# First message-passing layer: the last group's edges in four tiles instead of eight, and TensorE's far flag read ahead of the weights

## The chip, the cores and the metric

The kernel runs on one core of a Trainium2 chip. The metric is device time in microseconds of one execution, the median of several runs. Names of engines: TensorE (PE, with its weight loads as PEld), VectorE (DVE), ScalarE (ACT), GpSimd (POOL) and SyncE (SP).

## The reference

Two graph layers on 12,500 nodes with 32 features and 200,000 edges, which are sorted by target node. The first layer weighs each edge's source row with a matrix that a small network makes from the edge's features; the second only sums source rows.

```python
h = jnp.maximum(_layernorm(x, axis=-1), 0.0)
# first layer
h1 = jax.nn.relu(edge_feat @ W1 + b1)
w = (h1 @ W2 + b2).reshape(e, 4, MUL, MUL)
s_e, v_e = s[src], v[src]
m0 = ALPHA * (einsum('ei,eio->eo', s_e * sh0[:, None], w_000) + C110 * einsum('eim,em,eio->eo', v_e, sh1, w_110))
m1 = ALPHA * (einsum('ei,em,eio->eom', s_e, sh1, w_011) + einsum('eim,eio->eom', v_e * sh0[:, None, None], w_101))
x = x + segment_sum([m0, m1], dst) + self_products(s, v)
# second layer
h = jnp.maximum(_layernorm(x, axis=-1), 0.0)
x = x + (1.0 + eps) * h + segment_sum(h[src], dst)
```

## The kernel before

The edges are cut into 196 groups of 1024 (98 pairs of two groups, j = 0 and 1); a group is 8 tiles of 128 edges, edge e of a group lying in partition e // 8 and tile e % 8. 200,000 edges fill 195 groups and 320 edges of the last one; the other 704 places of it are padding, spread over all eight tiles. Everything is ordered by hand with semaphores; each engine runs its own program, most of it in a loop over pairs with some pairs ahead of the loop and behind it written out.

A group of the first layer goes through these steps:

- SyncE (`loads`, L382) brings its indices, its edge features and its spherical values.
- GpSimd (`gather`, L497) issues eight indirect gathers (L502), one for each tile, from the node table into one of two buffers. It does this in a loop over the pairs 1 to 97 (L510), and ahead of a group waits until VectorE has used up the rows of the group before the last.
- TensorE makes the hidden product (`hidden`, L828, matmul L837), ScalarE its relu (L595), TensorE the weights of the edges (`weights`, L853, matmul L865) in two halves of four tiles.
- ScalarE makes the one-hot matrix of the targets (`one_hot`: L603 for each tile, L608 for all) and scales the vector part of the rows (`scaled`, L618, for each tile). Its loop ends with the last pair (L662).
- VectorE (`messages`, L1183) scales rows (L1193 to L1202), multiplies weights with rows in two halves (L1210, L1218, L1225), sums the products (L1236, L1240), and joins them to the messages (L1248, L1256). Between L1248 and L1256 it adds the window sum of the group before to the accumulator (L1178). For that it reads a "far" flag and the window's base into registers (L1128, L1173).
- TensorE multiplies messages with the one-hot matrix (`window_sums`, L774), after the weights of the next group, since a group's trip on TensorE (`trip`, L869) holds weights(g), hidden(g + 1) and the window sum of group g - 1. The window sum waits for the messages and for the one-hot matrix; then the flag is loaded into a register (L749), and a block for targets outside the window (L751) is left out when it is 0.

In between, from pair 2 on, the engines make part of the second layer's count matrices: VectorE's keys (L1313, L1321), TensorE's products (L849), ScalarE's copies (L630, twelve a pair), and a large store by SyncE once in a pair (`pre_out`, L407).

After the last group TensorE sums its window, VectorE adds it, and TensorE transposes the accumulator (L784), in seven steps. Each step passes through VectorE (L1368, L1373, L1378 and others), ScalarE and GpSimd, and then the second layer begins; VectorE's first centering (L1378) also waits for the last of SyncE's large stores.

Of the kernel before, what the change touches and what calls it, by code (L numbers as in the profile page):

```python
# [35 lines left out]
P = 128  # L36
# [10 lines left out]
EDGES = GROUPS * GROUP  # L47
PAIRS = GROUPS // 2
# [36 lines left out]
HALVES = [(0, GATHERED // 2), (GATHERED // 2, GATHERED)]  # L85

# [16 lines left out]
def build(nc, x, src, src_gathered, dst_gathered, src_counted, dst_counted, dst_groups, dst_tiles, edge_t, sh, w1, b1, w2, b2, si0, si1, eps, out):  # L103
# [6 lines left out]
    with ctx:  # L110
# [250 lines left out]
        def _(sp):  # L361
# [64 lines left out]
            for u in range(2):  # L426
                sp.wait_ge(s_z[0][u], 16 * TILES * PAIRS)
                sp.dma_start(idx[u][:, 0:GATHERED], src_gathered[u, :, :]).then_inc(s_idx[1][u], 16)
# [34 lines left out]
        def _(pool):  # L463
# [33 lines left out]
            def gather(k, table_dram, z, i, j):  # L497
# [3 lines left out]
                for t in range(TILES):  # L501
# [65 lines left out]
        def _(act):  # L567
# [30 lines left out]
            def one_hot(g, j):  # L598
# [3 lines left out]
                for t in range(TILES):  # L602
# [4 lines left out]
                act.wait_ge(s_distance, TILES * (g + 1))  # L607
                act.activation(onehot[j][:, :, :], distance[:, :, :], ACT.Relu, bias=1.0,  # L608
                               scale=-1.0).then_inc(s_onehot[0], 1)

            def scaled(g, i, j):

                act.wait_ge(s_z[0][j], 16 * TILES * (i + 1))
# [3 lines left out]
                for t in range(TILES):  # L617
# [127 lines left out]
        def _(pe):  # L745
            def far_sums(k, i, j, rows, group):


                flag = pe.value_load(table[0:1, i, FAR_COL + 2 * k + j:FAR_COL + 2 * k + j + 1],  # L749
                                     min_val=0, max_val=1)  # L750
                with pe.If(flag):  # L751
# [7 lines left out]
                    with pe.Fori(0, SLOTS) as w:  # L759
                        pe.wait_ge(s_far_onehot[k], done + w + 1)  # L760
                        pe.wait_ge(s_far_acc[k], done + w + 1)
                        tiles = TILES if k == 0 else CTILES if j else GATHERED
# [7 lines left out]
            def window_sums(k, rows, onehot):  # L770

                tiles = GATHERED if k else TILES
# [96 lines left out]
            def trip(i, u):  # L869
# [3 lines left out]
                for j in range(2):  # L873
                    g = 2 * i + j
                    weights(i, u, j, isinstance(i, int) and g == 0)
# [4 lines left out]
                    if not (isinstance(i, int) and g == 0):  # L880
                        pe.wait_ge(s_msg, g)
                        pe.wait_ge(s_onehot[0], g)
                        far_sums(0, i if j else i - 1, 1 - j, msg[1 - j], g - 1)
                        if not (isinstance(i, int) and g == 1):
                            pe.wait_ge(s_acc[0], g - 1)
                        window_sums(0, msg[1 - j], onehot[1 - j])
# [14 lines left out]
            far_sums(0, PAIRS - 1, 1, msg[1], GROUPS - 1)  # L901
            pe.wait_ge(s_acc[0], GROUPS - 1)
            window_sums(0, msg[1], onehot[1])
# [39 lines left out]
            def second_layer(i, n, u):  # L943
# [3 lines left out]
                for k in range(len(online_tiles(i))):  # L947
# [15 lines left out]
                    if k == WINDOWS_AT:  # L963
# [8 lines left out]
                        with pe.If(flag):  # L972
                            far_sums(1, i, 0, z_split[u], 2 * i)
# [633 lines left out]
```

## Time and profile before

| | us |
|---|---|
| median of 3 runs | 3064.09 (3063.85 to 3064.63) |
| the profiled execution | 3064.34 |
| its span | 3062.5 |
| busy: PE / PEld / DVE / ACT / POOL | 2495.1 / 1895.1 / 2628.3 / 2472.0 / 2169.6 |
| first gather of the first layer (L502), start | 33.0 |
| last gather of the first layer, start | 2070.5 |
| first transpose of the accumulator (L784) | 2089.53 |

Times in a timeline are microseconds from the start of the span. A row of a timeline gives start, duration, engine, line, operation, what is written and read, and in brackets the idle time of the engine ahead of it with what ended that. In the view of waits a row gives the engine and line that waited, the one that released it, the microseconds in total, how often, and the longest.

### The profile page before, as it was taken

What the parts mean: (1) busy time and instruction counts of PE and PEld (TensorE: products, weight loads), DVE (VectorE), ACT (ScalarE), POOL (GpSimd) and SP (SyncE); (2) the same over time, 40 slices, a digit from 0 to 9 for tenths busy, and PEclk for the clock granted to TensorE, in tenths of its full rate; (3) what the DMA queues carried; (4) which work ended last, traced back from release to release, by engine and by line L of the source; (5) the groups of instructions that cost most, each with busy time, mean ns of one, the idle gap of its engine ahead of it and who ended that gap; (6) DMA issues with size and microseconds to landing.
All of it is one profiled execution on the core that took longest, in us unless ns stands there. A gap on an engine that the chain in (4) does not pass through costs nothing.

```text
span 3062.5 us, 82152 instructions
## 1 busy us (share of the span) xinstructions
PE 2495.1 (81%) x21537; PEld 1895.1 (62%) x21538; DVE 2628.3 (86%) x5053; ACT 2472.0 (81%) x5725; POOL 2169.6 (71%) x2192
## 2 busy tenths in 40 slices
PE   4777777777777777777777777774999999999998
PEld 3555555555555555555555555553888888888887
DVE  7999999999999999999999999997666666666665
ACT  4688888888888888888888888884877777777774
POOL 7677777777777777777777777774666666666663
PEclk9999999999999999999999999996999999999999
DMA  3122232222222232222222222222444444444443
GB/s 106 56 75 92 90 92 74 92 90 84 83 91 92 74 92 90 82 85 91 90 76 92 90 77 89 90 87 62 143 146 145 158 144 144 158 144 146 158 143 109
DMA packets 199464, 315.53 MB, mean 103 GB/s; under 512 B 112415, under 2 KB 173088, under 8 KB 174496
## 3 DMA queue, kind: packets, MB, share of 16 engines
q1 hardware_dynamic: 130434, 274.78, 25.4%
q0 software_dynamic: 68992, 40.28, 7.2%
q8 instruction: 19, 0.31, 0.0%
q14 instruction: 19, 0.16, 0.0%
HBM read 192.45 MB, written 122.41 MB: 103 GB/s over the span
## 4 chain that ended last, share of the span: by engine, by line
PE 39%; POOL 20%; issue 15%; DVE 11%; ACT 6%; DMA 6%; DVEq 1%; ACTq 0%; POOLq 0%; SPq 0%
POOL z_split L502 19%; PE last_bank L922 15%; PE banks L955 10%; PE banks L865 7%; DMA z_split<-table,idx 5%; DVE space_edges L1225 4%; ACT space_keys L618 4%; DVE space_edges L1218 2%; ACT space_nodes L725 2%; PE banks L837 2%; PE win_bank L774 2%; PE banks L849 1%; DVE h_split L1321 1%; DVE space_edges L1210 1%; PE win_bank L940 1%
## 5 line engine op out<-in xcount | busy, mean ns | idle before, releaser
L502 POOL DMA_INDIRECT z_split<-table,idx x1568 | 1523.9, 972 | 514.7 <-issue 471.6
L865 PE MATMUL banks<-w_sb,space_edges 128*128 128x256 f32 x3136 | 772.2, 390 | 169.0 <-DVE space_edges L1225 163.9
L549 POOL DMA_INDIRECT z_split<-table,idx x588 | 602.4, 1024 | 298.8 <-issue 146.5
L865 PEld LDWEIGHTS banks<-w_sb,space_edges 128*128 128x128 f32 x3136 | 585.7, 193 | 323.3 <-ACT space_edges L595 110.3
L774 PE MATMUL win_bank<-onehot,space_keys 128*32 128x128 f32 x3136 | 381.4, 275 | 306.3 <-issue 293.7
L774 PEld LDWEIGHTS win_bank<-onehot,space_keys 128*32 128x32 f32 x3136 | 328.3, 110 | 384.7 <-issue 383.7
L603 ACT ACTIVATE space_edges<-neg_iota,neg_loc 128x128 f32<-128x128 f32 x1568 | 477.7, 395 | 0.6 <-DVE fallback_rows L1119 0.6
L1236 DVE TENSOR_REDUCE space_keys<-space_edges 128x256 f32<-128x2048 f32 x196 | 446.1, 2276 | 0.0
L725 ACT ACTIVATE space_edges<-banks 128x1188 bf16<-128x1188 f32 x298 | 340.9, 1163 | 119.9 <-PE banks L955 119.8
L630 ACT ACTIVATE space_nodes<-banks 128x396 bf16<-128x396 f32 x576 | 285.1, 495 | 176.5 <-PE banks L849 171.5
L618 ACT ACTIVATE space_keys<-z_split,sh 128x24 f32<-128x24 f32 x1568 | 342.8, 302 | 96.0 <-DMA z_split<-table,idx 94.4
L725 ACT ACTIVATE space_nodes<-banks 128x1188 bf16<-128x1188 f32 x298 | 340.9, 1163 | 92.8 <-PE banks L955 92.8
L955 PE MATMUL banks<-space_keys,is_part 128*128 128x396 bf16 x1788 | 385.7, 333 | 35.3 <-DVE space_keys L1456 18.6
L1218 DVE TENSOR_TENSOR space_edges<-banks,space_keys 128x768 f32<-128x768 f32 x392 | 372.6, 951 | 33.9 <-ACT space_keys L618 31.4
L1454 DVE TENSOR_SCALAR is_part<-iota_part,src_part 128x128 bf16<-128x128 f16 x598 | 170.0, 284 | 230.8 <-PE banks L955 191.1
L1456 DVE TENSOR_SCALAR space_keys<-iota_key,key 128x1188 bf16<-128x1188 f16 x598 | 334.7, 560 | 0.0
L922 PEld LDWEIGHTS last_bank<-space_edges,h_split 128*96 128x96 bf16 x4802 | 288.6, 121 | 29.3
L922 PEld LDWEIGHTS last_bank<-space_nodes,h_split 128*96 128x96 bf16 x4802 | 287.4, 121 | 28.8 <-ACT space_nodes L725 0.6
L922 PE MATMUL last_bank<-space_edges,h_split 128*96 128x120 bf16 x4802 | 294.3, 214 | 0.0
L922 PE MATMUL last_bank<-space_nodes,h_split 128*96 128x120 bf16 x4802 | 293.1, 214 | 0.4 <-ACT counted_t L707 0.4
L630 ACT ACTIVATE space_nodes<-last_bank 128x396 bf16<-128x396 f32 x576 | 284.4, 494 | 0.0
L595 ACT ACTIVATE space_edges<-banks,b_sb 64x512 f32<-64x512 f32 x392 | 265.5, 677 | 12.5 <-PE banks L837 5.9
(140 smaller groups left out, 3185.7 us busy)
## 6 DMA issues: line engine op xcount, KB each, us to landing
pre_table<-space_nodes SPq DMA_DIRECT2D x96, 1188.0 KB
space_edges<-pre_table SPq DMA_DIRECT2D x48, 1188.0 KB
space_nodes<-pre_table SPq DMA_DIRECT2D x48, 1188.0 KB
z_split<-table,idx POOLq DMA_INDIRECT x2156
space_keys<-in_edge_t SPq DMA_DIRECT2D x196, 128.0 KB
idx<-in_src SPq DMA_DIRECT2D x196, 4.0 KB
sh<-in_sh SPq DMA_DIRECT2D x196, 16.0 KB
table<-h_split SPq DMA_DIRECT2D x5, 384.0 KB, 2.3
```

Of the source, the lines that this page charges most:

```text
L502: pool.indirect_dma_start(out=z[j][:, t, :], out_offset=None, in_=table_dram, in_offset=bass.IndirectOffsetOnAxis(ap=idx[j][:, t:t + 1], a ...
L549: pool.indirect_dma_start(out=z_split[u][:, t, :], out_offset=None, in_=table_2, in_offset=bass.IndirectOffsetOnAxis(ap=idx[u][:, t:t + 1] ...
L603: act.activation(distance[:, t, :], neg_iota[:, :], ACT.Abs, scale=-1.0, bias=neg_loc[:, bass.ds(g * TILES + t, 1)]).then_inc(s_distance, 1)
L618: act.activation(z_v[:, t // 4, :, t % 4, :], z[j][:, t, 0:3 * MUL].rearrange("p (m i) -> p m i", m=3), ACT.Copy, scale=sh_sb[j][:, t, 0:1 ...
L630: act.activation(staged[u][:, t, b * BANK_KEYS:(b + 1) * BANK_KEYS], pre_ps[(ROUNDS * u + r) % 2], ACT.Copy).then_inc(s_pre_staged, 1)
L725: act.activation(counts[u][:, t, :, :].rearrange("p (b s) n -> p b (s n)", b=3), counts_ps[(online_before(i if isinstance(i, int) else FIR ...
L774: mm = pe.matmul(win_ps[rows_of[k], :], rows[:, t, :], onehot[:, t, :], start=(t == 0), stop=(t == tiles - 1))
L865: mm = pe.matmul(w_ps[q][:, t, :], hid[q][:, t * P:(t + 1) * P], w2_sb[:, :], start=True, stop=True)
L922: mm = pe.matmul(counted_ps.rearrange("d (t n) -> d t n", n=SPAN), h_split[:, s, :], counts[1 - u][:, :, s, :], start=(s == 0), stop=(s == ...
L955: mm = pe.matmul(counts_ps[(phase + k) % 2][:, b, 0:BANK_KEYS], is_part[b4][:, :], is_key[b4][:, b * BANK_KEYS:(b + 1) * BANK_KEYS], start ...
L1218: dve.tensor_tensor(prod_bc[q][:, :, 0:3, :, :].rearrange("p t m o i -> p m t (o i)"), w[:, :, 192:256].unsqueeze(1).broadcast_to([P, 3, 4 ...
L1236: dve.tensor_reduce(sums[:, :, :, :].rearrange("p t c o -> p (t c o)"), products_bc.rearrange("p (n i) -> p n i", i=MUL), AX.X, ALU.add).t ...
```

## The change

Two edits of the first layer.

The host lays the last group's edges out so that its first 512 places are its tiles 0 to 3 (partition p holds places 4p to 4p + 3) and the rest, all padding, are tiles 4 to 7. In this group GpSimd gathers four tiles, ScalarE makes and scales four, VectorE multiplies only the first half and sums half as much, and TensorE's window sum has four tiles. The hidden product and the weights of the group stay as they are. As the group has its own code, the last pair leaves GpSimd's loop and the last two pairs leave ScalarE's.

TensorE loads the flag of group g - 1 at the head of its trip, ahead of the weights of group g, instead of after the wait for the messages. For the last group it loads it ahead of that wait. In the diff, `sm` is the part of `sums` that belongs to the group's tiles, and the host uses `by_tile` for the indices, targets, edge features and spherical values.

```diff
+LAST = GROUPS - 1
+LAST_TILES = TILES // 2 if N_EDGES - LAST * GROUP <= QUAD else TILES
...
+def message_tiles(g):
+    return LAST_TILES if isinstance(g, int) and g == LAST else TILES
...
-                for t in range(TILES):
+                for t in range(message_tiles(2 * i + j)):
                     pool.indirect_dma_start(
...
-            with pool.Fori(1, PAIRS) as i:
+            with pool.Fori(1, PAIRS - 1) as i:
                 for j in range(2):
                     pool.wait_ge(s_prod, 2 * (2 * i + j) - 2)
                     gather(0, table_1, z, i, j)
+            for j in range(2):
+                pool.wait_ge(s_prod, 2 * (2 * PAIRS - 2 + j) - 2)
+                gather(0, table_1, z, PAIRS - 1, j)
...
-                for t in range(TILES):
+                tiles = message_tiles(g)
+                for t in range(tiles):
                     act.activation(distance[:, t, :], neg_iota[:, :], ACT.Abs, scale=-1.0,
...
-                act.activation(onehot[j][:, :, :], distance[:, :, :], ACT.Relu, bias=1.0,
+                act.activation(onehot[j][:, 0:tiles, :], distance[:, 0:tiles, :], ACT.Relu, bias=1.0,
...
-                for t in range(TILES):
+                for t in range(message_tiles(g)):
                     act.activation(z_v[:, t // 4, :, t % 4, :],
...
-            with act.Fori(3, PAIRS // 2) as n:
+            with act.Fori(3, PAIRS // 2 - 1) as n:
                 for u in range(2):
                     for j in range(2):
                         group(2 * n + u, u, j)
+            for i in (PAIRS - 2, PAIRS - 1):
+                for j in range(2):
+                    group(i, i % 2, j)
...
-            def far_sums(k, i, j, rows, group):
-                flag = pe.value_load(table[0:1, i, FAR_COL + 2 * k + j:FAR_COL + 2 * k + j + 1],
+            def far_flag(k, i, j):
+                return pe.value_load(table[0:1, i, FAR_COL + 2 * k + j:FAR_COL + 2 * k + j + 1],
                                      min_val=0, max_val=1)
+            def far_sums(k, i, j, rows, group, flag):
                 with pe.If(flag):
...
                     g = 2 * i + j
+                    if not (isinstance(i, int) and g == 0):
+                        flag = far_flag(0, i if j else i - 1, 1 - j)
                     weights(i, u, j, isinstance(i, int) and g == 0)
...
                         pe.wait_ge(s_msg, g)
                         pe.wait_ge(s_onehot[0], g)
-                        far_sums(0, i if j else i - 1, 1 - j, msg[1 - j], g - 1)
+                        far_sums(0, i if j else i - 1, 1 - j, msg[1 - j], g - 1, flag)
...
+            flag = far_flag(0, PAIRS - 1, 1)
             pe.wait_ge(s_msg, GROUPS)
             pe.wait_ge(s_onehot[0], GROUPS)
...
-            window_sums(0, msg[1], onehot[1])
+            window_sums(0, msg[1], onehot[1], LAST_TILES)
...
+                tiles = message_tiles(g)
+                halves = tiles // 4
...
-                for q in range(2):
+                for q in range(halves):
...
-                dve.tensor_reduce(sums[:, :, :, :].rearrange("p t c o -> p (t c o)"),
-                                  products_bc.rearrange("p (n i) -> p n i", i=MUL),
+                dve.tensor_reduce(sm[:, :, :, :].rearrange("p t c o -> p (t c o)"),
+                                  products_bc[:, 0:1024 * halves].rearrange("p (n i) -> p n i", i=MUL),
...
+    place = np.arange(EDGES)
+    place[LAST * GROUP:] = LAST * GROUP + np.arange(GROUP).reshape(TILES // LAST_TILES, P, LAST_TILES)\
+        .transpose(1, 0, 2).ravel()
+    def by_tile(a):
+        return a[place].reshape((GROUPS, P, TILES) + a.shape[1:])
```

## Rows read from the trace of the kernel before

**Rows 1.** GpSimd's waits, 200 to 2050 us: engine, line, releaser, us in total, times, longest.
```profile
POOL z_split L502 <- issue: 431.7, 1355, 2.0
POOL z_split L502 <- DVE space_edges L1225: 22.6, 74, 0.3
POOL z_split L502 <- DMA idx<-in_src: 2.1, 7, 0.3
```

**Rows 2.** Timeline of GpSimd: fourth and eighth gather of group 195 (start, us, ...).
```profile
2065.47 0.94 POOL L502 DMA_INDIRECT z_split<-table,idx  x1 [0.30 <-issue]
...
2070.47 0.94 POOL L502 DMA_INDIRECT z_split<-table,idx  x1 [0.30 <-issue]
```

**Rows 3.** Stretches: us; busy PE, PEld, DVE, ACT, POOL; clock; DMA; GB/s.
```profile
2075.00:2092.00 17.00, 9.58 (x55) 7.73 (x56) 9.40 (x16) 2.65 (x10) 0.00 (x0) 0.70 0.25 91
1500.00:1600.00 100.00, 76.04 (x449) 53.28 (x448) 95.93 (x161) 86.07 (x242) 76.23 (x79) 1.00 0.29 89
```

**Rows 4.** TensorE's waits, 200 to 2050 us.
```profile
PE win_bank L774 <- issue: 280.6, 174, 1.7
PE banks L865 <- DVE space_edges L1225: 146.9, 175, 2.6
```

**Rows 5.** Timeline of VectorE and TensorE, end of group 194 to the first transpose.
```profile
2074.00 0.36 DVE L1256 TENSOR_TENSOR space_keys<-space_keys 128x192 f32<-128x192 f32 x1
...
2075.30 0.42 DVE L1193 TENSOR_TENSOR space_keys<-z_split,sh 128x192 f32<-128x192 f32 x1 [0.94 <-DMA z_split<-table,idx]
...
2076.14 0.42 DVE L1210 TENSOR_TENSOR space_edges<-banks,z_split 128x256 f32<-128x256 f32 x1
...
2077.16 0.96 DVE L1218 TENSOR_TENSOR space_edges<-banks,space_keys 128x768 f32<-128x768 f32 x1 [0.59 <-ACT space_keys L618]
...
2078.63 0.41 DVE L1210 TENSOR_TENSOR space_edges<-banks,z_split 128x256 f32<-128x256 f32 x1
...
2080.42 2.27 DVE L1236 TENSOR_REDUCE space_keys<-space_edges 128x256 f32<-128x2048 f32 x1
...
2083.74 0.35 DVE L1248 TENSOR_TENSOR space_keys<-space_keys,sh 128x192 f32<-128x192 f32 x1
...
2084.45 0.36 DVE L1256 TENSOR_TENSOR space_keys<-space_keys 128x192 f32<-128x192 f32 x1
...
2085.74 3.28 PE L774 MATMUL win_bank<-onehot,space_keys 128*32 128x128 f32 x16 [6.61 <-DVE space_keys L1256]
...
2089.53 2.69 PE L784 MATMUL banks<-identity,acc_sb 32*128 32x32 f32 x21 [0.50 <-DVE acc_sb L1178]
```

**Rows 6.** Chain of waits: start, us, what; two stretches, each in order of time.
```profile
2082.56 0.18 DVEq L1173
...
2131.59 0.40 issue
```

**Rows 7.** Timeline: ScalarE's copies for the second layer, VectorE's first centering.
```profile
2073.51 0.49 ACT L630 ACTIVATE space_nodes<-last_bank 128x396 bf16<-128x396 f32 x1
...
2079.40 0.49 ACT L630 ACTIVATE space_nodes<-last_bank 128x396 bf16<-128x396 f32 x1
...
2093.23 0.69 DVE L1378 SCALAR_TENSOR_TENSOR space_nodes<-stat,x_nm 128x512 f32<-128x512 f32 x1
```

**Rows 8.** Transfers, 2040 to 2092 us: GB/s in 40 slices; a queue of instructions.
```profile
GB/s 13 13 259 468 236 140 13 19 25 18 20 77 58 14 16 14 13 7 61 357 446 119 16 15 11 32 5 0 6 0 0 329 373 239 0 0 13 0 38 194
...
q8 instruction: 3, 0.05, 0.4%
```

**Rows 9.** Timeline: weights after long gaps, a window product in the loop, a wait.
```profile
1509.64 1.97 PE L865 MATMUL banks<-w_sb,space_edges 128*128 128x256 f32 x8 [2.44 <-DVE space_edges L1225]
...
1527.01 1.93 PE L774 MATMUL win_bank<-onehot,space_keys 128*32 128x128 f32 x16 [1.67 <-issue]
...
2057.04 3.00 PE L865 MATMUL banks<-w_sb,space_edges 128*128 128x256 f32 x8 [1.93 <-DVE space_edges L1225]
...
2066.71 0.96 DVE L1218 TENSOR_TENSOR space_edges<-banks,space_keys 128x768 f32<-128x768 f32 x1 [1.45 <-ACT space_keys L618]
```

More of the change, by code:

```diff
@@ L606, in one_hot @@
                     act.wait_ge(s_win[0], g - 1)
[L607 to L608 removed]
+                act.wait_ge(s_distance, TILES * g + tiles)
+                act.activation(onehot[j][:, 0:tiles, :], distance[:, 0:tiles, :], ACT.Relu, bias=1.0,
                                scale=-1.0).then_inc(s_onehot[0], 1)
             def scaled(g, i, j):
[L613 removed]
+                act.wait_ge(s_z[0][j], 16 * (TILES * i + message_tiles(g)))
                 act.wait_ge(s_sh[j], 16 * (i + 1))
@@ L761, in far_sums @@
                         pe.wait_ge(s_far_acc[k], done + w + 1)
-                        tiles = TILES if k == 0 else CTILES if j else GATHERED
+                        tiles = message_tiles(group) if k == 0 else CTILES if j else GATHERED
                         for t in range(tiles):
@@ L768, in far_sums, with window_sums @@
                     pe.sem_inc(s_far_done, 1)
-            def window_sums(k, rows, onehot):
-                tiles = GATHERED if k else TILES
+            def window_sums(k, rows, onehot, tiles):
                 for t in range(tiles):
@@ L898, in _ @@
                 trip(i, i % 2)
+            flag = far_flag(0, PAIRS - 1, 1)
             pe.wait_ge(s_msg, GROUPS)
             pe.wait_ge(s_onehot[0], GROUPS)
-            far_sums(0, PAIRS - 1, 1, msg[1], GROUPS - 1)
+            far_sums(0, PAIRS - 1, 1, msg[1], GROUPS - 1, flag)
             pe.wait_ge(s_acc[0], GROUPS - 1)
-            window_sums(0, msg[1], onehot[1])
+            window_sums(0, msg[1], onehot[1], LAST_TILES)
             pe.wait_ge(s_acc[0], GROUPS)
@@ L1183, in messages @@
             def messages(g, i, j, first):
-                out_m, zz, s = msg[j], z[j], sh_sb[j]
-                dve.wait_ge(s_z[0][j], 16 * TILES * (i + 1))
+                tiles = message_tiles(g)
+                halves = tiles // 4
+                out_m, zz, s = msg[j][:, 0:tiles, :], z[j][:, 0:tiles, :], sh_sb[j][:, 0:tiles, :]
+                zs, vs, ps, sm = (a[:, 0:tiles] for a in (z_s, v_sh, p_sh, sums))
+                dve.wait_ge(s_z[0][j], 16 * (TILES * i + tiles))
                 dve.wait_ge(s_sh[j], 16 * (i + 1))
@@ L1216, in messages @@
                     dve.wait_ge(s_zs, 2 * (g + 1))
-                    dve.wait_ge(s_scaled, TILES * (g + 1))
+                    dve.wait_ge(s_scaled, TILES * g + tiles)
                     dve.tensor_tensor(
@@ L1248, in messages @@
                 dve.tensor_tensor(
-                    p_sh[:, :, :, :], sums[:, :, 3:4, :].broadcast_to([P, TILES, 3, MUL]),
-                    s[:, :, 1:4].unsqueeze(3).broadcast_to([P, TILES, 3, MUL]), ALU.mult)\
+                    ps[:, :, :, :], sm[:, :, 3:4, :].broadcast_to([P, tiles, 3, MUL]),
+                    s[:, :, 1:4].unsqueeze(3).broadcast_to([P, tiles, 3, MUL]), ALU.mult)\
                    .then_inc(s_p_sh, 1)
@@ L1257, in messages @@
                     out_m[:, :, 0:3 * MUL].rearrange("p t (m o) -> p t m o", m=3),
-                    sums[:, :, 0:3, :], p_sh[:, :, :, :], ALU.add).then_inc(s_msg, 1)
+                    sm[:, :, 0:3, :], ps[:, :, :, :], ALU.add).then_inc(s_msg, 1)
             keys = key[:, 0:PAIRS * CTILES]
@@ L1580 @@
         "dst_groups": dst_p.reshape(PAIRS, 2, GROUP),
-        "dst_tiles": dst_p.reshape(GROUPS, P, TILES).transpose(1, 0, 2).reshape(P, GROUPS * TILES),
-        "edge_t": padded(edge_attr_32, EDGES).reshape(GROUPS, P, SUBS, TILES // SUBS, D_EDGE)
+        "dst_tiles": by_tile(dst_p).transpose(1, 0, 2).reshape(P, GROUPS * TILES),
+        "edge_t": by_tile(padded(edge_attr_32, EDGES)).reshape(GROUPS, P, SUBS, TILES // SUBS, D_EDGE)
         .transpose(0, 2, 4, 3, 1).reshape(GROUPS, P, SUB),
-        "sh": padded(edge_attr_4, EDGES).reshape(GROUPS, P, TILES, 4),
+        "sh": by_tile(padded(edge_attr_4, EDGES)),
         "w1": np.asarray(L0_gnn_W1),
```

31 lines of the change are left out of this document (16 added, 15 removed).

## The prediction

> **What bounds the kernel now.** I read the waits of each engine over the first layer's steady part first, because a group that is cut from a loop saves what the bounding engine spends on it, and a wait that is moved saves only if somebody was late. GpSimd's waits [rows 1]: 1436 idle pieces, 456.4 us together, 0.32 us each, and few much longer (2.0 at most). A gather of the last group follows the one before at 1.25 us: the eighth starts 5.00 us after the fourth [rows 2]. So GpSimd issues gathers back to back; its 0.30 us between two gathers is not a wait for anyone. Eight gathers are 10.0 us a group; 1436 in 1850 us, with the few longer pauses, make 10.3, and that is the pace of the first layer. VectorE is close behind: 95.9 of 100 us busy in a stretch in the middle, TensorE 76.0 [rows 3]. TensorE's waits [rows 4] show two in every group: 280.6 us in 174 pieces, 1.61 each, ahead of the window product (L774), put to "issue", and 146.9 us in 175, 0.84 each, ahead of the weights (L865), for VectorE's products. The reader is to see that TensorE waits for others twice a group and that GpSimd waits for no one.
>
> Then the end of the layer, in order of time, where the loop's cover is gone: VectorE on the last group (195), TensorE's last window product, the first transpose [rows 5]. Behind the eighth gather the rows wait for each other one by one, so here a removed piece counts, unless something else is next.
>
> **Part 1, the flag ahead of the weights.** No wait is added on TensorE; the register load of the flag moves past the weights (L865), the hidden product (L837) and two products for the second layer (L849). Behind it on TensorE stand the weights, for which VectorE's products and, through L849, ScalarE's copies wait. What the load costs there no row shows; it is between 0 (covered) and the whole gap between message and window product, which in the last group is 2085.74 - 2084.81 = 0.93 us [rows 5]. Cover: the 0.84 us that TensorE waits ahead of the weights, to which comes what the window product gains, since it starts that much earlier. So in the 194 groups before I take 0, in both directions: the time goes from one gap of TensorE to the other, and GpSimd's pace doesn't hear of it. Without the cover it would cost at most 0.93 us a group on an engine with 24% idle.
>
> At the end it counts once. From the last message to the last window product 0.93 us pass. What is left is a wait that ends and a branch: the nearest row is the first window product of the second layer, which has its flag in a register already and starts 0.40 us after the gather that it waits for has landed [rows 6]. I take 0.45 (bounds 0, nothing left, to 0.93, all of it): **-0.48 us**.
>
> **Part 2, four tiles instead of eight in group 195.** GpSimd leaves out four gathers: its end comes 5.0 us earlier [rows 2]. That is not the saving. In the old kernel VectorE had finished group 194 at 2074.36 (2074.00 + 0.36) and the rows of group 195 arrived at 2075.30, so the gathers held it up by only 0.94 us [rows 5]. With four, the last starts at 2065.47; landing took 2075.30 - 2070.47 = 4.83 us for the old last one, which gives 2070.3 at the latest, 4 us ahead of need. Next late is VectorE itself, still on group 194, and ScalarE, whose copies for the second layer end at 2074.00 [rows 7].
>
> From 2074.36 on, old against new, all from [rows 5] unless said:
> - Wait for rows: 0.94 to 0. **-0.94**.
> - Scaling (L1193 to L1210), 0.84 with 8 tiles: half the elements, three short instructions; I take 0.60. **-0.24**.
> - L1210 to L1218 1.02, of which 0.59 a wait for ScalarE's eight scalings. Those are four now, and start at 2074.0 instead of 2075.30; eight take 1.75, four 0.87: done at 2074.9, before VectorE wants them (2074.36 + 0.60 + 0.43 = 2075.4). 0.43 is left. **-0.59** (0, if the wait stays).
> - First half's products to L1210 of the second half, 1.47 (2077.16 to 2078.63): unchanged. Second half, 2078.63 to 2080.42: gone. **-1.79**.
> - The two sums, L1236 start to L1248 start, 3.32. Half the elements would be 1.66. But VectorE's sequencer loads the flag and the window's base meanwhile and is done at 2082.74 [rows 6], 2.32 after L1236 began; with halved sums that is what L1248 waits for. I take 2.41. **-0.91** (bound -1.66, if the loads run ahead).
> - L1248 to the message's end, 2083.74 to 2084.81, 1.07: two of its three instructions halved, 0.83. **-0.24**.
> - Window product, 16 passes in 3.28: the granted clock in this stretch is 0.70 on average [rows 3], and a pass takes 0.205 against 0.12 in the loop [rows 9], so this product ran at the lower level, 1.2 GHz, after a gap of 6.61. Eight passes: 1.64 at that level. **-1.64** (at 2.4 GHz 0.97, another -0.67, of which VectorE's loads for the last addition would hide part).
> - Addition and first transpose after it, 0.51: unchanged.
>
> Sum: 0.48 + 0.94 + 0.24 + 0.59 + 1.79 + 0.91 + 0.24 + 1.64 = **6.8 us** earlier at the first transpose, 2082.7 instead of 2089.53. What else must be there by then: ScalarE's last two copies (they end at 2079.89), and the large store to the second layer's table that VectorE's centering waits for; its bytes move in three of the forty slices, 2080.3 to 2084.2 [rows 8], while centering would come at 2093.23 - 6.8 = 2086.4 [rows 7]. Both are in time, the second by about 2 us. The second layer has no fixed time in it and moves as a whole.
>
> TensorE's hidden product and weights for the second half are still computed; they lie beside VectorE's first half and cost nothing.
>
> **Part 3, unrolled code.** GpSimd's last pair and ScalarE's last two pairs leave their loops. GpSimd's cover is the 4 us above. For ScalarE I take 0, bounds 0 to 1.5: in 2040 to 2092, when VectorE's and TensorE's loops end, three blocks of instructions came on one queue [rows 8], and the largest wait of VectorE in that time, 1.45, was for ScalarE's scalings [rows 9]. The Trainium skill, "Runtime: NRT & Kernel Launch", section "Instruction fetch mechanics", says that a sequencer reads ahead block by block and that a taken branch out of the blocks at hand stalls it; by that rule the longer straight code costs one more block read ahead, and the sum would stay at 6.8. No row here shows the blocks by engine.
>
> The profiled execution took 3064.34 us, its span 3062.5: 1.84 outside it, which stay. It lies 0.25 above the median. 3064.34 - 6.8 = 3057.5; on the median, 3064.09 - 6.8 = **3057.3**.
>
> **Rivals.**
> *Less at the end.* The wait for ScalarE stays (+0.59), the load is only half of TensorE's gap or the branch is the whole of it (+0.48), and ScalarE's code or TensorE's clock in groups 192 to 194 takes 1 to 1.5. There TensorE's weights had just run at the low clock (3.00 us after a gap of 1.93, against 1.97 after a gap of 2.44 at another place), and VectorE waited 1.45 [rows 9]; whether that falls on group 194 again isn't settled. Together 4.3 to 6: 3058.1 to 3059.8.
> *More at the end.* That drop misses group 194 (-1.45), or the sums aren't held by the loads (-0.75): 8 to 9, 3055 to 3056.
> *The loop gets faster.* The chain of waits runs through TensorE's gap in many groups. If that were the pace, 0.48 us x 194 groups = 93 us, 2971. Against it: GpSimd's back-to-back gathers [rows 1].
> *Slower: the clock.* The change joins TensorE's idle time ahead of the weights: 0.84 + about 0.5 to 0.9. If the clock then fell to 1.2 GHz in each group, as at 2057, VectorE would wait 1.45 a group [rows 9], where its idle share of 4.1% in a 10.3 us group leaves 0.42 [rows 3]. (1.45 - 0.42) x 180 groups between 200 and 2050 = 185 us, 3249. It decides from 0.42 / 1.45 = 29% of the groups on. Against it: the gap ahead of L774, 1.61 a group, costs no clock now (1.00 granted), and the two gaps only trade lengths. The Trainium skill, "TensorE: Matmul & The Clock Gate", section "Part 1: The HAM clock gate", has the clock follow how busy TensorE was lately; by that rule a longer wait ahead of the weights is what makes them start slow. The rows agree at 2057 and don't at 1509.
> *The change doesn't do what it says,* the flag's register being loaded again or the branch costing all: 0.93 stays, within "less".
>
> **How the numbers follow.** A measurement of this kernel tells 0.2% from no change, 6.1 us, so from 3058.0 down. Forecast (6.2 to 8): 0.47. Less (3 to 6.1): 0.33. More: 0.13. Loop faster: 0.02. Slower: 0.05, the clock for the most part, the rest instructions that come late in the longer code. Faster is 0.47 + 0.13 + 0.02 = 0.62, same 0.33, slower 0.05. The range takes in "less" down to 3.7 us and "more" to 9: 3055.0 to 3060.4.
>
> **What would show it.** Right: GpSimd's 1564 gathers of the first layer still 1.25 us apart; the gap ahead of L774 shorter by about 0.5 and the one ahead of L865 longer by as much, with no change of pace; VectorE going from L1256 of group 194 to L1193 of group 195 without a wait; L1236 to L1248 in 2.4; the last window product in eight passes of 0.2; the first transpose near 2082.7; from there everything as before. Wrong: a wait of GpSimd in the loop, weights of 3 us in many groups, ScalarE idle at "issue" in groups 192 to 195, or a second layer that takes another time than from 2089.53 to the end now.

## The result and the profile after

| | us |
|---|---|
| after, median of 7 runs | 3054.76 (3051.76 to 3057.07) |
| before, beside it, median of 7 | 3064.09 (3061.5 to 3066.6) |
| ratio | 0.9967, interval 0.9958 to 0.9976 |
| forecast | 3057.3, range 3055.0 to 3060.4 |

The change makes the kernel 9.3 us faster by the medians, 10.1 by the ratio (3064.09 x 0.0033; the interval says 7.4 to 12.9). The forecast was 6.8, and the median lies 0.24 us below its range. The direction was right, and so was the path to the first transpose but for the size of one wait; what was missed lies for the most part behind it, where the sum had nothing. The profiled execution took 3057.07 us, the longest of the seven, with a span of 3055.3.

Waits of the kernel after, 200 to 2050 us (who waited, for whom, us in total, times, longest), answering to [rows 1, 4]:

```profile
POOL z_split L508 <- issue: 440.2, 1374, 2.0
PE banks L880 <- DVE space_edges L1246: 274.2, 180, 3.6
...
PE win_bank L789 <- DVE space_keys L1278: 142.6, 169, 1.0
...
POOL z_split L508 <- DVE space_edges L1246: 15.9, 52, 0.3
POOL z_split L508 <- DMA idx<-in_src: 3.7, 12, 0.3
```

GpSimd still issues back to back: 1438 idle pieces of 0.32 us. TensorE's two gaps have traded lengths: 1.52 us a piece instead of 0.84 ahead of the weights, 0.84 instead of 1.61 ahead of the window product. The second gap is now put to VectorE's message, for which it waits, where before the flag's load came last.

Timeline of VectorE and TensorE of the kernel after, from the end of group 194 to the first transpose, answering to [rows 5]:

```profile
2074.96 0.36 DVE L1278 TENSOR_TENSOR space_keys<-space_keys 128x192 f32<-128x192 f32 x1
2075.24 0.28 DVE L1214 TENSOR_TENSOR space_keys<-z_split,sh 128x96 f32<-128x96 f32 x1
...
2075.84 0.42 DVE L1231 TENSOR_TENSOR space_edges<-banks,z_split 128x256 f32<-128x256 f32 x1
2077.09 0.96 DVE L1239 TENSOR_TENSOR space_edges<-banks,space_keys 128x768 f32<-128x768 f32 x1 [0.82 <-ACT space_keys L628]
...
2078.56 1.21 DVE L1257 TENSOR_REDUCE space_keys<-space_edges 128x128 f32<-128x1024 f32 x1
...
2080.44 0.26 DVE L1270 TENSOR_TENSOR space_keys<-space_keys,sh 128x96 f32<-128x96 f32 x1
...
2081.05 0.26 DVE L1278 TENSOR_TENSOR space_keys<-space_keys 128x96 f32<-128x96 f32 x1
...
2081.61 1.91 PE L789 MATMUL win_bank<-onehot,space_keys 128*32 128x128 f32 x8 [3.61 <-DVE space_keys L1278]
2084.03 2.22 PE L799 MATMUL banks<-identity,acc_sb 32*128 32x32 f32 x17 [0.50 <-DVE acc_sb L1196]
```

VectorE goes from group 194 to group 195 without a wait, multiplies one half, its sums are half as long, and the window product takes eight passes. From the end of group 194's messages (2075.32) to the first transpose 8.71 us, where before it was 15.17 [rows 5]. Beyond the first transpose the two kernels should run alike by the prediction. They don't. GpSimd's timeline, kernel before, then after: first and second gather of the second layer (after: also the sixth).

```profile
2120.98 1.63 POOL L549 DMA_INDIRECT z_split<-table,idx  x1 [2.55 <-DMA table<-h_split]
2123.96 1.19 POOL L549 DMA_INDIRECT z_split<-table,idx  x1 [1.35 <-issue]
```

```profile
2115.53 1.61 POOL L558 DMA_INDIRECT z_split<-table,idx  x1 [2.57 <-DMA table<-h_split]
2117.45 0.99 POOL L558 DMA_INDIRECT z_split<-table,idx  x1 [0.30 <-issue]
...
2122.49 0.94 POOL L558 DMA_INDIRECT z_split<-table,idx  x1 [0.30 <-issue]
```

A pause of 1.35 us has become 0.30. And TensorE's timeline, before, then after: second and last window product of the second layer.

```profile
2144.04 0.50 PE L774 MATMUL win_bank<-onehot,z_split 128*96 128x128 bf16 x6
...
3027.40 0.49 PE L774 MATMUL win_bank<-onehot,z_split 128*96 128x128 bf16 x6
```

```profile
2138.11 0.50 PE L789 MATMUL win_bank<-onehot,z_split 128*96 128x128 bf16 x6
...
3020.02 0.50 PE L789 MATMUL win_bank<-onehot,z_split 128*96 128x128 bf16 x6
```

The same 96 pairs of the second layer take 883.36 us before and 881.91 after, though none of its instructions was changed.

One execution of each does not weigh these pieces, since the end of layer 1 differs from one to the next. So here are means of three profiles with eight tiles (before, e1, e3 below) and three of the change (after, e4, e18), in us:

| stretch | forecast | eight tiles | four | difference |
|---|---|---|---|---|
| fourth gather of group 195 until VectorE can start on that group | -0.94 | 10.15 | 8.36 | -1.79 |
| from there to the first transpose | -5.89 | 14.24 | 8.04 | -6.20 |
| first transpose to first gather of layer 2 | 0 | 31.46 | 31.49 | 0 |
| first to second gather of layer 2 | 0 | 2.98 | 1.92 | -1.06 |
| second gather to the end of the span | 0 | 939.28 | 937.13 | -2.15 |
| together | -6.83 | | | -11.2 |

The fourth gather itself starts between 2062.7 and 2066.3 in these six, on average 0.7 us later in the three of the change, so that the spans differ by 10.5 us. The forecast column divides the prediction's 6.83 into the wait for rows and the rest. Of the last line's 2.15, 1.90 lie between the second and the last window product. The experiments ask for the cause of each line.

### The profile page after: what moved, and what is told of

Its sections match the earlier page's. It is cut to its first block, busy times and chain, and to the rows that moved or that the text cites. A ratio compares the mean times of both kernels' runs of the same rounds, so it can differ in the third digit from the quotient of the medians.

```text
span 3055.3 us, 82088 instructions
## 1 busy us (share of the span) xinstructions
PE 2512.1 (82%) x21529; PEld 1907.1 (62%) x21530; DVE 2621.1 (86%) x5050; ACT 2465.5 (81%) x5717; POOL 2162.6 (71%) x2188
## 4 chain that ended last, share of the span: by engine, by line
PE 39%; POOL 21%; issue 17%; DVE 9%; ACT 6%; DMA 6%; DVEq 1%; SPq 0%; ACTq 0%; POOLq 0%
POOL z_split L508 21%; PE last_bank L940 15%; PE banks L973 10%; PE banks L880 8%; DMA z_split<-table,idx 4%; ACT space_keys L628 3%; DVE space_edges L1246 3%; ACT space_nodes L738 2%; PE banks L852 2%; DVE space_edges L1239 2%; DMA idx<-in_src 1%; PE win_bank L789 1%; PE banks L864 1%; PE win_bank L958 1%; DVE h_split L1343 1%
## 5 line engine op out<-in xcount | busy, mean ns | idle before, releaser
L880 PE MATMUL banks<-w_sb,space_edges 128*128 128x256 f32 x3136 | 788.0, 396 | 303.7 <-DVE space_edges L1246 299.1
L880 PEld LDWEIGHTS banks<-w_sb,space_edges 128*128 128x128 f32 x3136 | 597.0, 197 | 461.8 <-ACT space_edges L604 185.6
L973 PE MATMUL banks<-space_keys,is_part 128*128 128x396 bf16 x1788 | 387.6, 334 | 33.7 <-DVE space_keys L1478 17.9
L1239 DVE TENSOR_TENSOR space_edges<-banks,space_keys 128x768 f32<-128x768 f32 x391 | 371.2, 949 | 43.0 <-ACT space_keys L628 41.8
```

What stands on the lines that cost most here:

```text
L880: mm = pe.matmul(w_ps[q][:, t, :], hid[q][:, t * P:(t + 1) * P], w2_sb[:, :], start=True, stop=True)
L973: mm = pe.matmul(counts_ps[(phase + k) % 2][:, b, 0:BANK_KEYS], is_part[b4][:, :], is_key[b4][:, b * BANK_KEYS:(b + 1) * BANK_KEYS], start ...
L1239: dve.tensor_tensor(prod_bc[q][:, :, 0:3, :, :].rearrange("p t m o i -> p m t (o i)"), w[:, :, 192:256].unsqueeze(1).broadcast_to([P, 3, 4 ...
```

## The experiments

**Which edit brings it (e1 to e4, one chip).** e1 is the kernel before with the flag ahead; e2 the change with the flag at its old place; e3 the same with eight tiles, so that only the unrolled loops are left; e4 the change.

```diff
@@ e1, TensorE
+                    if not (isinstance(i, int) and g == 0):
+                        flag = far_flag(0, i if j else i - 1, 1 - j)
                     weights(i, u, j, isinstance(i, int) and g == 0)
...
-                        far_sums(0, i if j else i - 1, 1 - j, msg[1 - j], g - 1)
+                        far_sums(0, i if j else i - 1, 1 - j, msg[1 - j], g - 1, flag)
@@ e2, against the change: the flag is loaded in far_sums
+                flag = far_flag(k, i, j)
@@ e3, against e2
-LAST_TILES = TILES // 2 if N_EDGES - LAST * GROUP <= QUAD else TILES
+LAST_TILES = TILES
```

> Only the flag's load is moved; the last group keeps eight tiles and the loops stay. Theory of the forecast: GpSimd sets the pace, so the loop gains nothing and only the last window product starts sooner: 0.65 us less (gap from message to product 0.93 before, 0.28 in the trace of the change), 3063.4. Rival, the loop gains from the flag what the forecast missed (the change came out some 3 us below it): 3 us less or more, 3061 or below.

> Only the last group's four tiles (with the loops shortened for them); the flag is loaded where it was. Theory of the forecast: 6.5 less 0.65 at the end of the first layer, and 1.2 if GpSimd's pause ahead of the second layer's second gather (1.35 us before, 0.30 in the trace of the change) goes with the shifted code: 7 us less, 3057. Rival (the flag brings the rest): 6 us less or not so much, 3058 or above.

> Only the loops of GpSimd and ScalarE are shortened and their last pairs written out; all groups have eight tiles, the flag is loaded where it was. Theory of the forecast: no change, within 1 us of before; if the pause ahead of the second layer's second gather goes with the longer code rather than with the number of gathers, 1.2 us less, with that gap at 0.30 in the trace. Rival (a fetch of late code costs time): 1 to 2 us more.

> The change as it is, once more, beside the others on one chip. If what it gained beyond the forecast was the spread of runs, its ratio comes out nearer to 6.8 us less (3057.3) than to 9.5; if it is real, near 3054.5 again, and the sum of the parts tells which part brings it.

Measured against before: e1 1.0002 (0.9993 to 1.0011), e2 0.9959 (0.9946 to 0.9973), e3 1.0001 (0.9992 to 1.001), e4 0.9965 (0.9953 to 0.9977). All the measurable gain is the four tiles'; e1's rival, that the loop gains 3 us by the flag, falls. e2's 3052.1 us lies below both values that were expected (3057, 3058 or above), which left out most of what layer 2 gains. The flag's load does shorten TensorE's last gap: from message to window product 0.31 us in e1 (2083.58 to 2083.89), 0.94 in e3. That is too little to be timed here. e1 also shows what was wrong with the wait for rows; VectorE's timeline of e1, last message of group 194 and start of group 195:

```profile
2069.69 0.36 DVE L1261 TENSOR_TENSOR space_keys<-space_keys 128x192 f32<-128x192 f32 x1
2074.08 0.42 DVE L1198 TENSOR_TENSOR space_keys<-z_split,sh 128x192 f32<-128x192 f32 x1 [4.03 <-DMA z_split<-table,idx]
```

VectorE waited four us here, not 0.94. In the profile of before group 194 ended later, 8.9 us after the fourth gather against 6.7 in e1; there a half of weights had run at a granted clock of 0.63 (3.00 us), and VectorE had waited 1.45 for ScalarE's scalings [rows 9]. The later group 194 ends, the less of the wait for rows is seen.

**Gathers or engines (e5 to e8, one chip).** e5 is the change with all eight gathers; e6 the reverse, only the gathers cut, so that the four tiles of padding hold rows of an earlier group, which go to a node that is dropped. e7 keeps eight tiles and adds a gather behind them; e8 adds four to the change.

```diff
@@ e5, GpSimd (and the waits for the rows)
-                for t in range(message_tiles(2 * i + j)):
+                for t in range(TILES):
@@ e6, every engine but GpSimd
 def message_tiles(g):
-    return LAST_TILES if isinstance(g, int) and g == LAST else TILES
+    return TILES
@@ e7 (with LAST_TILES = TILES; e8 has range(4))
                 gather(0, table_1, z, PAIRS - 1, j)
...
+            for t in range(1):
+                pool.indirect_dma_start(
+                    out=spare[:, t, :], out_offset=None, in_=table_1,
...
```

> The changed kernel (four tiles in group 195), but GpSimd gathers all eight tiles of group 195 and VectorE, ScalarE and SyncE wait for all eight; products, sums and window stay at four tiles. Theory G (the 3 us that the sum left out hang on the number of gathers): the pause ahead of the second gather of the second layer comes back (first to second gather 2.98 us instead of 1.92), the second layer from its second gather to the end takes 939.3 us instead of 937.2, and VectorE waits again for the rows of group 195 (from the fourth gather of group 195 to the first transpose 2.5 to 4 us more than 16.4): about 3059.5 us, 6 above the change. Rival W (only the wait for rows hangs on the gathers, layer 2's 2 us on the shorter code or on other engines' phase): pause 1.92 or 2.98, layer 2 still 937.2, about 3057 us.

> The changed kernel with the edges laid out tile by tile, but only GpSimd's gathers of group 195 (and the waits for them) are cut to four; scaling, products, sums and window take all eight tiles, and the four tiles of padding read rows left from an earlier group, which land on a node that is dropped. Theory G: the wait for rows (2.5 to 4 us in the kernels with eight tiles), the pause (1.06) and layer 2's 2.1 us go: 3064.6 - 6 = about 3058.5 us. Rival W: only the wait goes: about 3061.5 us. The prediction's own reading (wait 0.94, nothing else): 3063.6 us.

> Eight tiles in group 195 as before (loops shortened, flag ahead), plus one more gather behind the last group's eight, of node 0 into a buffer of its own that nobody reads. Theory H (the rows of the last gather land 5 us after its start because no gather follows it, 2.3 us when one does): the rows of group 195 land some 2.5 us earlier, VectorE waits for them under 1.5 us after group 194's messages, and the time falls by about 2.5 us to 3062 us. Rival (the rows land late for another reason, such as the transfer itself): 3064.6 us or up to 1.2 us above, landing unchanged.

> The changed kernel with four tiles in group 195, plus four gathers behind its four, of node 0 into a buffer that nobody reads, so that the number of gathers is again what it was before. Theory G: the pause ahead of the second layer's second gather is 1.36 us again (2.98 from first to second) and layer 2 takes 939.3 us: 3053.7 + 3.1 = about 3056.8 us, with no wait of VectorE for rows. Rival W: layer 2 stays at 937.2 us: 3053.7 us, or 3054.8 with the pause back.

| | ratio to before | VectorE's wait for rows, us | from first to second gather of layer 2, us | from second to last window product, us |
|---|---|---|---|---|
| e5 | 0.9977 (0.9968 to 0.9986) | 3.60 | 2.98 | 882.16 |
| e6 | 0.9989 (0.998 to 0.9998) | 0 | 1.91 | 883.99 |
| e7 | 1.0002 (0.9993 to 1.0011) | 4.61 | 1.86 | 884.55 |
| e8 | 0.9969 (0.9957 to 0.9981) | 0 | 2.98 | 881.83 |

Three answers. The wait for rows comes with the eight gathers (e5) and goes with four (e6). The pause ahead of the second gather goes with the *number* of gathers: it stands ahead of the 1570th of the kernel, and is back when four unread ones are put in (e8). In e7, with one more, the 1570th is the first of layer 2: the pause has left the second, and the first starts 34.09 us after the first transpose instead of 31.46. Layer 2's 2 us don't go with the gathers (e5 882.16, e6 883.99): theory G fell there, W held. Theory H fell too: with a gather behind the last one the rows still came late (wait 4.61).

**Why the rows are late (e9, e10, one chip).** The software queue's rows of the kernel before, 2068.50 to 2075.30 us and 1000 to 1600 us (packets, MB, share of 16 engines' time), show it busy with few packets:

```profile
q0 software_dynamic: 159, 0.08, 63.5%
...
q0 software_dynamic: 14880, 7.65, 7.5%
```

That is 0.635 x 6.8 x 16 / 159 = 0.43 us a packet against 0.075 x 600 x 16 / 14880 = 0.05. Two things are special there: 704 of the last group's edges are padding and all read node 0, and a store of counts of 1188 KB runs at the same time (2064 to 2068).

```diff
@@ e9, against e3's eight tiles, flag ahead (host)
-        "src": by_tile(src_p),
+        "src": by_tile(src_spread),
@@ e10, e3's eight tiles, flag ahead, SyncE
-            with sp.Fori(2, PAIRS // 2) as n:
+            with sp.Fori(2, PAIRS // 2 - 1) as n:
...
+                if i < PAIRS - 1:
+                    pre_out(i - 1, (i - 1) % 2)
+            sp.wait_ge(s_z[0][1], 16 * TILES * PAIRS)
+            pre_out(PAIRS - 2, (PAIRS - 2) % 2)
             pre_out(PAIRS - 1, (PAIRS - 1) % 2)
```

> Eight tiles in group 195 as before (the kernel of the loops alone, with the flag ahead), but in the first layer the 704 edges of padding name nodes spread over the table instead of node 0 all of them. In the trace of before the software queue's 159 packets of 2068.50 to 2075.30 took 63.5% of 16 engines' time, 0.43 us each, against 0.05 us in 1000 to 1600 (14880 packets, 7.5%). Theory P (rows of padding that all read one node hold the queue up): the packets of group 195 take 0.05 us again, its rows land some 2.3 us after the last gather's start, VectorE waits for them under 1 us after group 194's messages, and the kernel takes 2 to 3.5 us less than 3064.5: about 3061.8 us. Theory B (the 1188 KB of counts that go to the table from 2064 to 2068 hold it up): as before, 3064.5 us, rows 5 us after the last gather's start.

> Eight tiles in group 195 as before (the kernel of the loops alone, with the flag ahead), but SyncE writes the counts of the last pair but one (1188 KB, in before from 2064 to 2068, amid the gathers of group 195) only once the rows of group 195 have landed. Theory B (the transfer holds the rows up): rows land about 2.3 us after the last gather's start and the kernel takes 2 to 3.5 us less: about 3061.8 us. Theory P (padding that reads one node holds them up): rows still land some 5 us after the last gather's start and the time is 3064.5 us. If both are needed, this run and the one with spread padding each gain.

Software queue of e9, 2071 to 2077, then VectorE's last message of group 194 and its start on group 195:

```profile
q0 software_dynamic: 131, 0.07, 7.2%
```

```profile
2076.71 0.36 DVE L1278 TENSOR_TENSOR space_keys<-space_keys 128x192 f32<-128x192 f32 x1
2076.98 0.41 DVE L1214 TENSOR_TENSOR space_keys<-z_split,sh 128x192 f32<-128x192 f32 x1
```

The same of e10, the queue from 2068 to 2073:

```profile
q0 software_dynamic: 128, 0.07, 15.8%
```

```profile
2073.62 0.36 DVE L1285 TENSOR_TENSOR space_keys<-space_keys 128x192 f32<-128x192 f32 x1
2073.90 0.41 DVE L1221 TENSOR_TENSOR space_keys<-z_split,sh 128x192 f32<-128x192 f32 x1
```

Either one takes the whole wait away: packets cost 0.05 us in e9 and 0.10 in e10. The queue's last packet ends 2.1 us after the start of the last gather in e9 and 2.7 in e10, against 4.5 to 5.4 in before, e1 and e3, so it is the rows that come earlier and not group 194 that ends later. From the fourth gather to the first transpose it is 22.25 and 22.32 us, 2.1 less than the 24.4 of eight tiles. So both are needed for the wait, the padding on one node and the store beside it. In the times the gain is not shown: 0.9998 (0.9989 to 1.0007) and 0.9992 (0.9983 to 1.0001); 2.1 us would be 0.9993, and both intervals hold it as well as no change.

**Layer 2 (e11 to e16, one profiled execution each).** By e5 and e6 its 2 us hang on the engines that compute. e11 and e12 let one engine alone do eight tiles. e13 to e16 are about TensorE's list, the instructions of its whole program in order, in which the second layer's loop stands behind the first layer's code. The change shortens the list by eight products: four of the window, four in the branch for far edges, which is not run.

```diff
@@ e11, ScalarE (one_hot, scaled); e12, VectorE (messages); eight_tiles returns TILES
-                tiles = message_tiles(g)
+                tiles = eight_tiles(g)
@@ e13, TensorE, far_sums
-                        tiles = message_tiles(group) if k == 0 else CTILES if j else GATHERED
+                        tiles = TILES if k == 0 else CTILES if j else GATHERED
@@ e14, TensorE, last window; e15: e13 and e14
-            window_sums(0, msg[1], onehot[1], LAST_TILES)
+            for t in range(2 * LAST_TILES):
+                n = t % LAST_TILES
+                mm = pe.matmul(win_ps[rows_of[0], :], msg[1][:, n, :], onehot[1][:, n, :],
+                               start=(n == 0), stop=(n == LAST_TILES - 1))
+            mm.then_inc(s_win[0], 1)
@@ e16, against e6, TensorE, far_sums and last window
-                        tiles = message_tiles(group) if k == 0 else CTILES if j else GATHERED
+                        tiles = gather_tiles(group) if k == 0 else CTILES if j else GATHERED
-            window_sums(0, msg[1], onehot[1], TILES)
+            window_sums(0, msg[1], onehot[1], LAST_TILES)
```

> The changed kernel, but ScalarE alone works on all eight tiles of group 195 (8 distances and 8 scalings, as before; rows left from an earlier group stand in the last four). What is asked is where the second layer's 2 us come from, from the second layer's second window product to its last: 883.8 us with eight tiles, 881.9 us with four. Theory S (ScalarE's number of instructions decides): 883.8. Theory V or T (VectorE's or TensorE's): 881.9. End of layer 1 at most 1 us later than in the change.

> The changed kernel, but VectorE alone works on all eight tiles of group 195 (both halves' products, sums over eight tiles; the last four hold rows left from an earlier group and are read by nobody). Theory V (VectorE's number of instructions decides the second layer's 2 us): second window product of the second layer to the last 883.8 us. Theory S or T: 881.9. The first transpose comes some 4 us later than in the change (1.79 of products, 1.6 of the two sums, 0.2 of the rest).

> The changed kernel, but TensorE's branch for far edges of group 195, which is not run, holds eight products again instead of four. If the place of the code alone decides the second layer's 2 us: second window product to the last 883.9 us. If instructions that are run decide, or other engines: 881.9.

> The changed kernel, but TensorE runs the four products of group 195's window twice, the second time over the first, so that it runs as many as before. If the four products that are run decide the second layer's 2 us: 883.9 us from its second window product to the last. If not: 881.9. The first transpose comes about 1 us later than in the change.

> Both at once: eight products in the branch that is not run, and the window's four products run twice. TensorE's list of instructions is then as long as in before, and if its length decides the second layer's 2 us, the second window product to the last takes 883.9 us here even where neither alone does it; if several engines decide together, 881.9.

> GpSimd gathers four tiles of group 195, ScalarE and VectorE work on all eight, and TensorE sums and lists four. If TensorE's list decides the second layer's 2 us: 881.9 us from the second window product to the last, although VectorE and ScalarE do what they did before. If VectorE and ScalarE together decide: 883.9.

Second to last window product: e11 881.72, e12 881.84, e13 880.17, e14 880.26, e15 884.17, e16 881.83 us. TensorE's timelines of e13, then e15:

```profile
2137.44 0.50 PE L789 MATMUL win_bank<-onehot,z_split 128*96 128x128 bf16 x6
...
3017.61 0.50 PE L789 MATMUL win_bank<-onehot,z_split 128*96 128x128 bf16 x6
```

```profile
2134.59 0.50 PE L789 MATMUL win_bank<-onehot,z_split 128*96 128x128 bf16 x6
...
3018.76 0.50 PE L789 MATMUL win_bank<-onehot,z_split 128*96 128x128 bf16 x6
```

Neither expected value came in e13 and e14: four products back make layer 2 *shorter*, run or not run; eight back make it as long as before. Sorted by the length of TensorE's list, all twenty profiles fall apart without overlap: full list 883.36 to 884.55 (eight profiles), four less 880.08 to 880.26 (three, with e17), eight less 881.72 to 882.16 (nine). What the other engines do makes no difference (e16: they work on eight tiles). So where TensorE's second-layer loop lies in its list sets its pace, by up to 4 us in 884; e13 and the change run the very same instructions.

The traces also show where in the loop the time goes. From 2200 to 3000 us one trip of the loop, two pairs, takes on average 18.36 us in before, 18.28 in e13 and 18.32 after. Within a trip the products start alike to 0.001 us, except at two spots: the first counts product of each pair (L955 in before, L973 in e13 and after), ahead of which the list has the load of that pair's flag and, once in a trip, the loop's end. Against e13 these two come 0.045 and 0.031 us later in before, 0.029 and 0.011 after. TensorE's waits, 2300 to 2900 us, show the first of the two, in before, then e13:

```profile
PE banks L955 <- ACT space_nodes L725: 9.8, 32, 0.3
```

```profile
PE banks L973 <- ACT space_nodes L738: 8.6, 33, 0.3
```

These are 0.31 and 0.26 a trip. The Trainium skill, "Runtime: NRT & Kernel Launch", section "Instruction fetch mechanics", has instructions brought in by blocks, and a taken branch out of the blocks at hand wait for a new one. The traces do not show such waits here: from 2200 to 3000 us none of the twenty profiles has a packet of instructions on any queue, where e13 has 13 from 2100 to 2200. What makes these two spots take longer at one place in the list than at another stays open.

**The better place, timed (e17, e18, one chip).** e17 is e13's kernel, e18 the change.

> The change with four more products in TensorE's branch for far edges of the last group, which is not run (the kernel of the code alone, timed). By the profiles its second layer is 1.7 us shorter than the change's (880.2 against 881.9 us): about 1.7 us below the change on the same chip, some 11.8 us below before (ratio 0.9962). If the times do not follow, the two are the same.

> The change as it is, on the same chip as the kernel above. The four parts found make 24.4 - 17 = 7.4 us up to the first transpose, 1.06 us of pause, 2.1 us of layer 2: some 10.5 us below before (ratio 0.9966), second window product to the last 881.9 us. The prediction's sum alone: 6.8 us (0.9978).

e17 3051.97 us, 0.9958 (0.9944 to 0.9972); e18 3054.26 us, 0.9966 (0.9954 to 0.9977). The medians differ by 2.3 us, as the 1.8 of the profiles (880.08 against 881.90) would have it, but the intervals overlap: e17's second layer is the shorter one by the profiles, and the gain is not shown by the times. Timeline of TensorE in e18, last window product and first transpose:

```profile
2080.09 1.06 PE L789 MATMUL win_bank<-onehot,space_keys 128*32 128x128 f32 x8 [2.51 <-DVE space_keys L1278]
2082.59 2.69 PE L799 MATMUL banks<-identity,acc_sb 32*128 32x32 f32 x21 [1.45 <-DVE acc_sb L1196]
```

## Why the prediction was right or wrong

- **"The second layer has no fixed time in it and moves as a whole": failed,** and this is the larger error. It gained 1.06 us by a pause of GpSimd that hung on the number of gathers (e5, e6, e8), and 2.15 behind that, 1.90 of them by the place of TensorE's loop (e13 to e16); the other 0.25 stays open. The prediction's own sign of being wrong came: from the first transpose to the end it is 972.9 us in the profile of before and 971.3 after. Rows that bear on the pause were there: GpSimd's pieces of up to 2.0 us in [rows 1] were called "the few longer pauses" and not located.
- **"The gathers held it up by only 0.94 us": the size failed.** It is the difference of two times that vary, rows landing 9.8 to 10.7 us after the fourth gather and group 194 ending 6.7 to 8.9 after it (before, e1, e3). One profile showed the smallest of the three waits, 0.94, 4.03 and 2.49. On average the start of group 195 gained 1.79. That the rows would be early with four tiles was right.
- **What bounds the loop: right.** GpSimd's pieces and the trade of TensorE's gaps are as written, and e1's ratio of 1.0002 (0.9993 to 1.0011) leaves nothing for "the loop gets faster" and no 185 us for "slower: the clock". Yet that rival's mechanism seems to be there on a small scale. Of some 360 halves of weights from 200 to 2050 us, 4 took over 3.0 us in each of the three profiles with the flag at its old place (before, e2, e3), and 7 to 10 in each of the seventeen with the flag ahead; counted from 2.5 us the two sets touch, 4 to 9 and 9 to 18. One of the kernel after, at a granted clock of 0.50:

```profile
1944.44 3.75 PE L880 MATMUL banks<-w_sb,space_edges 128*128 128x256 f32 x8 [3.28 <-DVE space_edges L1246]
```

That is at most 10 of 180 groups, far below the 29% from which the prediction has it decide.

- **The flag at the end, -0.48: right in kind, small.** From the last message to the window product it is 0.31 us in e1, where it was 0.93.
- **The wait for ScalarE, -0.59: right in two profiles of three.** In e4 and e18 it was gone, and L1231 to L1239 took 0.34 against 0.43 in the forecast. In the profile after it stayed, 0.82 of 1.25: group 195's weights ran 3.47 us there (at 2069.37) against 1.97 in e18, and ScalarE's copies, which the forecast has end at 2074.0, ended at 2076.17. The 1.45 that part 3 calls VectorE's largest wait of 2040 to 2092 is so only up to the last group: VectorE then waited 4.37 for the last window product.
- **Scaling, products, sums.** Scaling took 0.60 and the products of one half 1.47, both as forecast. The sums took 1.88 in the profile after and 1.72 in e4 and e18, not 2.41: VectorE's register loads held them less (done 1.56 us after the sums began in the profile after, where the forecast took 2.32 from before). This is the part of the rival "more at the end" that came.
- **Window and addition.** The product took 1.91 in the profile after, 0.24 a pass at a granted clock of 0.50, against 1.64 in the forecast. In e18 it took 1.06, 0.13 a pass at 1.00, but the wait for VectorE's addition was 1.45 instead of 0.50: 2.50 us to the transpose against 2.42. The forecast had VectorE's loads hide part of what a faster product gives; they hid all of it.
- **Unrolled code, 0: right** for ScalarE and GpSimd (e3, 1.0001). Part 3 weighed code for these two alone, while the list that mattered was TensorE's, of which part 2 cuts eight products.

Forecast and misses together: 6.83 + 0.85 (wait for rows) + 0.31 (the rest of the path) + 1.06 (pause) + 2.15 (behind it) = 11.2 us by the six profiles. The times gave 10.1 (7.4 to 12.9).

## What to carry to other kernels

A wait read from one execution is the difference of two arrivals that vary; before it goes into a sum, look at both in other places or runs. Padding that names one node can hold up a gather when a large store runs beside it: spread it, or leave it out. And where a kernel is timed to 0.1%, adding or removing a few instructions ahead of a loop can move that loop's pace by as much as the edit is worth, so an edit wants a twin of equal length before its gain is believed.

## What was not expected of the hardware

- GpSimd pauses 1.66 to 2.01 us ahead of every 112th gather: the 114th, 226th and so on to the 1458th in the kernel before, and 1.35 ahead of the 1570th. In the change the 1570th is layer 2's sixth gather, and has no pause (2122.49, above), nor has in either kernel any of the 1682nd to the 2130th, all of layer 2 (0.30 or 0.31 ahead of each); why not stays open.
- A packet of rows that all read one node took 0.10 us with the large store moved away and 0.43 while and after it ran beside them, against 0.05 for rows of many nodes.
- The pace of TensorE's second-layer loop by the length of its list: 880.2, 881.9 and 884.0 us for the same 96 pairs, with all of the difference at two spots of a trip and no packet of instructions moved meanwhile.
- With the flag ahead TensorE's wait before the weights grew from 0.84 to 1.52 us a piece, and over 3.0 us went 7 to 10 of some 360 halves of weights in place of 4.
